# V's P7 and P4 products move both parts of W as one 512-column operand into whole banks; three other users of banks move over

### Which function is being tuned?

```python
output = x @ w                       # 256x512 @ 512x512, the V of the kernel
q, k   = x @ wq, x @ wk
alpha  = q @ k.T                     # 256x256
alpha  = maximum(alpha, 0) * (adj != 0)
alpha  = softmax(alpha, axis=1)      # over the first of the two node axes
y      = x + alpha @ output
out    = (y - mean(y)) / sqrt(var(y) + 1e-5)
```

### Which lines change?

W's two parts become one tensor `w_parts`, in which for each block and each k the 256 columns of the high part are followed by the 256 of the low part. In V's P7 and P4 the matmuls x_hi*w_hi and x_hi*w_lo become one matmul of 512 columns, whose two halves land in the two halves of one bank (bank_y[:, c]); x_lo*w_hi stays a matmul of 256 columns, into the first half. `sum_v` of A22 and of A21 therefore adds two halves of 512 elements a partition, one after the other, instead of one. V now takes both banks of bank_y, so T's P7 and P4 go to the banks of the scores (except in the first group) and b's output rows to o_bank[0], bank_y[0], bank_y[1], o_bank[0]. The waits follow the banks, and in the vector engine's group `split_b(i + 1, A12)` moves behind `split_v(b, A12)`.

```diff
@@ -120,8 +120,9 @@
         g_hi = sb("g_hi", [P, 7, 2, N], F32R)
         g_lo = sb("g_lo", [P, 7, 2, N], F32R)
-        w_hi = sb("w_hi", [P, 7, 2, N], F32R)
-        w_lo = sb("w_lo", [P, 7, 2, N], F32R)
+        w_parts = sb("w_parts", [P, 7, 2, 2, N], F32R)
+        w_hi, w_lo = w_parts[:, :, :, 0], w_parts[:, :, :, 1]
         neg_mean = sb("neg_mean", [P, R])
         square_sum = sb("square_sum", [P, R])
         var_eps = sb("var_eps", [P, R])
@@ -169,12 +170,16 @@
         chain = ctx.enter_context(nc.psum_tensor("chain", [P, 2, 2, N], F32))
         bank_y = ctx.enter_context(nc.psum_tensor("bank_y", [P, 2, 2, N], F32))
         bank_z = bank("bank_z")
-        chain_v, y_v = chain[:, :, 0], bank_y[:, 1]
+        chain_v = chain[:, :, 0]
         o_bank = [bank(f"o_bank{i}") for i in range(3)]
         s_bank = o_bank[1:]
+        ob_bank = [o_bank[0][:], bank_y[:, 0], bank_y[:, 1], o_bank[0][:]]
         g_bank = [o_bank[0][:], o_bank[1][:], o_bank[2][:], bank_y[:, 1]]
         v0_bank = [bank_y[:, 0], o_bank[0][:], o_bank[1][:], o_bank[0][:]]
@@ -201,6 +206,8 @@
         t_filled, t_copied, t_summed, c12_copied = sem("t_filled"), sem("t_copied"), sem("t_summed"), sem("c12_copied")
         v_filled, v_copied, v_summed = sem("v_filled"), sem("v_copied"), sem("v_summed")
+        v_half_summed = sem("v_half_summed")
         t_hi_ready, t_lo_ready = sem("t_hi_ready"), sem("t_lo_ready")
         v0_filled, v_hi_ready, v_lo_ready = sem("v0_filled"), sem("v_hi_ready"), sem("v_lo_ready")
         s_filled, o_filled, half_filled = sem("s_filled"), sem("o_filled"), sem("half_filled")
@@ -223,7 +230,7 @@
         LAST_HALVES = [(A22, 2, 1), (A22, 3, 1), (A21, 2, 0), (A21, 3, 0)]
-        last_to = [o_bank[2][:, 1], bank_y[:, 0, 1], chain[:, 0, 0], chain[:, 1, 0]]
+        last_to = [o_bank[2][:, 1], bank_z[:, 1], chain[:, 0, 0], chain[:, 1, 0]]
@@ -353,8 +360,8 @@
             def t_half(i, c, pairs, to=None):
                 if to is None:
-                    to = {P2: bank_z[:, pairs], P7: bank_y[:, c, pairs],
-                          P4: bank_y[:, c, pairs]}.get(i, chain[:, c, pairs])
+                    to = {P2: bank_z[:, pairs], P7: s_bank[c][:, pairs],
+                          P4: s_bank[c][:, pairs]}.get(i, chain[:, c, pairs])
                 xh, xl = left_parts(i)
                 u, b, cols = LEFT[i], G_PLACE[RIGHT[i]], slice(c * P, (c + 1) * P)
                 for k in range(2):
@@ -364,10 +371,18 @@
                 last.then_inc(t_filled, 1)
             def v_half(i, c, slot):
-                to = {P2: bank_z[:, c], P7: y_v[:, c], P4: y_v[:, c]}.get(i, chain_v[:, c])
                 xh, xl = left_parts(i)
                 u, b, rows = LEFT[i], W_PLACE[RIGHT[i]], slice(c * P, (c + 1) * P)
-                opens = i == P1 or (i in (P2, P7) and c == 0)
+                if i in (P7, P4):
+                    for k in range(2):
+                        nc.tensor.matmul(bank_y[:, c], xh[:, slot, u, k, rows], w_parts[:, b, k],
+                                         start=(i == P7 and k == 0), stop=False, skip_group_check=True)
+                        last = nc.tensor.matmul(bank_y[:, c, 0], xl[:, slot, u, k, rows], w_hi[:, b, k],
+                                                start=False, stop=(k == 1 and closes(i)), skip_group_check=True)
+                    last.then_inc(v_filled, 1)
+                    return
+                to = bank_z[:, c] if i == P2 else chain_v[:, c]
+                opens = i == P1 or (i == P2 and c == 0)
                 for k in range(2):
                     last = add_chunk(to, (xh[:, slot, u, k, rows], xl[:, slot, u, k, rows]),
                                      (w_hi[:, b, k], w_lo[:, b, k]), k == 0 and opens, k == 1 and closes(i), True)
@@ -393,6 +408,8 @@
                 both = slice(0, 2)
                 xs_split(S3)
+                pe.wait_ge(added, 8 * i - 6)
                 t_half(P7, 0, both)
                 pe.wait_ge(v_lo_ready, 8 * i - 4 + V_AT[1][A12])
@@ -403,7 +420,7 @@
                 pe.wait_ge(v_summed, V_SUMS * (2 * i - 2) + 2)
                 x_split(A12)
                 t_half(P2, 0, both)
-                pe.wait_ge(v_summed, V_SUMS * (2 * i - 2) + 3)
+                pe.wait_ge(added, 8 * i - 5)
                 t_half(P7, 1, both)
                 sum_taken(1)
                 t_half(P2, 1, both)
@@ -453,10 +470,10 @@
                 xs_split(S3)
                 pe.wait_ge(v_lo_ready, 1)
-                t_half(P7, 0, both)
+                t_half(P7, 0, both, bank_y[:, 0])
                 pe.wait_ge(gt_summed, 8)
-                t_half(P7, 1, both)
+                t_half(P7, 1, both, bank_y[:, 1])
                 pe.wait_ge(t_copied, 1)
                 pe.wait_ge(gt_lo_ready, G_ORDER.index(T2) + 1)
                 xs_split(S2)
@@ -477,9 +494,9 @@
                 pe.wait_ge(t_summed, 3)
                 pe.wait_ge(gt_lo_ready, G_ORDER.index(D4) + 1)
                 pe.wait_ge(a_lo_ready[1], A_LO[1][A22])
-                t_half(P4, 0, both)
+                t_half(P4, 0, both, bank_y[:, 0])
                 pe.wait_ge(t_summed, 4)
-                t_half(P4, 1, both)
+                t_half(P4, 1, both, bank_y[:, 1])
             def fill_v(p, slot, first=False):
@@ -581,12 +598,11 @@
             def fill_s_a(i):
+                pe.wait_ge(t_summed, T_SUMS * i + 6)
                 pe.wait_ge(t_lo_ready, 8 * i + T_LO[0][A12])
-                pe.wait_ge(added, 8 * i - 2)
                 fill_scores(0, 0)
                 pe.wait_ge(a_lo_ready[0], 4 * i + A_LO[0][A21])
                 pe.wait_ge(t_lo_ready, 8 * i + 4)
-                pe.wait_ge(added, 8 * i - 1)
                 fill_scores(0, 1)
             def fill_first_s():
@@ -626,9 +642,12 @@
                         pe.wait_ge(added, R * p)
                     for n in range(M):
+                        if M * g + n == 1:
+                            pe.wait_ge(v_summed, V_SUMS * (p - 1) + 3)
                         if M * g + n == 3:
                             pe.wait_ge(added, R * p + 1)
-                        fill_row(M * g + n, o_bank[(M * g + n) % 3][:])
+                        fill_row(M * g + n, ob_bank[M * g + n])
             def fill_first_o():
@@ -680,6 +699,8 @@
                 fill_t(i)
                 fill_o_b(i)
                 fill_s_a(i)
+                pe.wait_ge(added, 8 * i - 1)
                 fill_v(2 * i, 0)
                 fill_s_b(i)
                 fill_o_a(i)
@@ -1118,7 +1139,10 @@
                 dve.wait_ge(t_copied, COPIES * i + COPIED[copied] + c + 1)
                 dve.wait_ge(t_filled, HALVES * i + (T_FIRST if first else T_DONE)[product, c])
                 part = parts[:, BLOCK_AT[u], c]
-                bank = bank_y[:, c] if u != A11 else o_bank[0][:] if first and c else bank_z[:]
+                if u == A11:
+                    bank = o_bank[0][:] if first and c else bank_z[:]
+                else:
+                    bank = bank_y[:, c] if first else s_bank[c][:]
                 nc.vector.tensor_tensor(part, part, bank, ALU.add).then_inc(t_summed, 1)
             def sum_v(p, u):
@@ -1126,7 +1150,12 @@
                 dve.wait_ge(v_copied, COPIES * (p - 1) + COPIED[copied] + 2)
                 dve.wait_ge(v_filled, HALVES * (p - 1) + V_DONE[product, 1])
                 part = parts[:, BLOCK_AT[u], :, 0]
-                nc.vector.tensor_tensor(part, part, bank_z[:] if u == A11 else y_v, ALU.add).then_inc(v_summed, 1)
+                if u == A11:
+                    nc.vector.tensor_tensor(part, part, bank_z[:], ALU.add).then_inc(v_summed, 1)
+                else:
+                    nc.vector.tensor_tensor(part, part, bank_y[:, :, 0], ALU.add).then_inc(v_half_summed, 1)
+                    dve.wait_ge(v_half_summed, 2 * (p - 1) + {A22: 1, A21: 2}[u])
+                    nc.vector.tensor_tensor(part, part, bank_y[:, :, 1], ALU.add).then_inc(v_summed, 1)
             def split_t_a(i, u):
                 dve.wait_ge(t_hi_ready, 8 * i + T_HI[0][u])
@@ -1235,13 +1264,13 @@
                 sum_t(i, A21, 1)
                 split_t_a(i, A12)
                 normalise(y, 0, 0)
-                residual(z, i - 1, 1, 0)
-                residual(z, i - 1, 1, 1)
+                residual(z, i - 1, 1, 0, ob_bank[0])
+                residual(z, i - 1, 1, 1, ob_bank[1])
                 normalise(y, 0, 1)
                 normalise(y, 0, 2)
-                residual(z, i - 1, 1, 2)
+                residual(z, i - 1, 1, 2, ob_bank[2])
                 split_t_a(i, A21)
-                residual(z, i - 1, 1, 3)
+                residual(z, i - 1, 1, 3, ob_bank[3])
                 normalise(y, 0, 3)
                 means(z)
@@ -1302,9 +1331,9 @@
                     means(a)
                     sum_v(b, A22)
                     sum_v(b, A11)
-                    split_b(i + 1, A12)
                     invert(b)
                     split_v(b, A12, V_AT[1])
+                    split_b(i + 1, A12)
```

### What does the profiler show before the change?

How to read it: one execution, slowest core, us unless ns; L and a number is a source line. 1 busy time by engine, 2 the same in 40 slices (tenths; PEclk the granted TensorE clock), 3 DMA queues, 4 the chain that set the end, 5 groups by cost and what they waited for, 6 DMA issues and landing times.

```text
span 519.0 us, 9822 instructions
## 1 busy us (share of the span) xinstructions
PE 510.6 (98%) x3206; PEld 464.0 (89%) x3206; DVE 379.1 (73%) x744; ACT 330.9 (64%) x756; POOL 263.4 (51%) x199
## 2 busy tenths in 40 slices
PE   8999999999999999999999999999999999999995
PEld 7779998899989998899988999889998999889994
DVE  6997855776848677586866778577684866757586
ACT  6855756386763857649474586638676385764677
POOL 1799884339535377145651486433953537610011
PEclk9999999999999999999999999999999999999998
DMA  8412151044520626025350342405342061501426
GB/s 291 175 61 83 67 182 58 20 124 163 178 84 20 221 62 242 20 61 182 116 203 20 125 139 110 175 20 151 132 179 84 20 222 61 202 1 35 168 90 235
DMA packets 30367, 62.05 MB, mean 120 GB/s; under 512 B 2064, under 2 KB 2320, under 8 KB 30352
## 3 DMA queue, kind: packets, MB, share of 16 engines
q1 hardware_dynamic: 30064, 61.48, 34.7%
q10 hardware_dynamic: 288, 0.39, 0.2%
HBM read 45.09 MB, written 16.78 MB: 119 GB/s over the span
## 4 chain that ended last, share of the span: by engine, by line
PE 95%; DMA 1%; SPq 1%; DVE 1%; issue 1%; ACT 0%; POOLq 0%; POOL 0%; DVEq 0%; ACTq 0%
PE o_bank L339 12%; PE o_bank L340 12%; PE o_bank L341 12%; PE chain L339 11%; PE chain L341 11%; PE chain L340 11%; PE bank_y L339 6%; PE bank_y L340 6%; PE bank_y L341 6%; PE bank_z L341 3%; PE bank_z L340 3%; PE bank_z L339 3%; DMA xn<-in_w 1%; SPq L293 0%; SPq L289 0%
## 5 line engine op out<-in xcount | busy, mean ns | idle before, releaser
L1560 POOL TENSOR_TENSOR s_lo<-xs,s_hi 128x512 fp32r<-128x512 f32 x56 | 76.4, 1378 | 36.7 <-ACT s_hi L727 36.7
L1555 POOL TENSOR_TENSOR a_lo<-xt,a_hi 128x512 fp32r<-128x512 f32 x42 | 57.5, 1375 | 61.3 <-ACT a_hi L719 61.3
L339 PE MATMUL o_bank<-t_hi,a_hi 128*128 128x256 f32 x256 | 72.5, 283 | 0.0
L340 PE MATMUL o_bank<-t_lo,a_hi 128*128 128x256 f32 x256 | 72.4, 283 | 0.0
L341 PE MATMUL o_bank<-t_hi,a_lo 128*128 128x256 f32 x256 | 72.4, 283 | 0.0
L1565 POOL TENSOR_TENSOR rstd<-var_eps,minus_half 128x4 f32<-128x4 f32 x14 | 14.2, 1017 | 92.6 <-DVE var_eps L1202 92.6
L750 ACT COPY parts<-chain 128x256 f32<-128x256 f32 x90 | 33.2, 369 | 43.3 <-PE chain L341 42.1
L1122 DVE TENSOR_TENSOR parts<-parts,bank_y 128x512 f32<-128x512 f32 x32 | 22.0, 688 | 41.9 <-ACT parts L736 25.8
L1551 POOL TENSOR_TENSOR xs<-xt 128x512 f32<-128x512 f32 x28 | 36.8, 1325 | 27.9 <-DMA xt<-in_x_t 27.9
L339 PE MATMUL chain<-w_hi,s_hi 128*128 128x256 f32 x180 | 50.9, 283 | 0.0
L340 PE MATMUL chain<-w_lo,s_hi 128*128 128x256 f32 x180 | 50.9, 283 | 0.0
(11 more groups left out here) (209 smaller groups left out, 1648.6 us busy)
## 6 DMA issues: line engine op xcount, KB each, us to landing
xn<-in_x SPq DMA_DIRECT2D x16, 1024.0 KB, 5.2
xt<-in_x_t SPq DMA_DIRECT2D x60, 256.0 KB, 3.1
out<-xn SPq DMA_DIRECT2D x14, 1024.0 KB, 5.3
adj<-in_adj_t SPq DMA_DIRECT2D x16, 512.0 KB, 4.8
xn<-in_wq_t SPq DMA_DIRECT2D x4, 256.0 KB, 4.0
xn<-in_w SPq DMA_DIRECT2D x4, 256.0 KB, 6.9
out<-xn SPq DMA_DIRECT2D x2, 512.0 KB, 3.1
parts<-in_wk_t SPq DMA_DIRECT2D x3, 256.0 KB, 4.5
```

Of the source, the lines that this page charges most:

```text
L339: nc.tensor.matmul(dst, a[0], b[0], start=first, stop=False, skip_group_check=shared)
L340: nc.tensor.matmul(dst, a[0], b[1], start=False, stop=False, skip_group_check=shared)
L1555: nc.gpsimd.tensor_tensor(a_lo[:, slot, u], xt[:, u], a_hi[:, slot, u].bitcast(F32), ALU.subtract).then_inc(a_lo_ready[slot], 1)
L1560: nc.gpsimd.tensor_tensor(s_lo[:, slot, s], xs[:, s], s_hi[:, slot, s].bitcast(F32), ALU.subtract).then_inc(s_lo_ready[slot], 1)
```

### How long did it take before?

| what | value |
|---|---|
| time, median of 3 | 521.08 us |
| time of the profiled execution | 520.78 us |
| its span | 519.0 us |
| TensorE (PE) busy | 510.6 us, 98% |
| weight loads (PEld) busy | 464.0 us, 89% |
| VectorE (DVE) busy | 379.1 us, 73% |
| ScalarE (ACT) busy | 330.9 us, 64% |
| GpSimd (POOL) busy | 263.4 us, 51% |
| TensorE's share of the chain that ended last | 95% |
| granted TensorE clock, mean | 0.997 |

### What did the forecast say?

TensorE's matmul stream was taken to bound the kernel: 120 x 0.013 = 1.55 us shorter, with new waits put at nothing, gives 521.08 - 1.55 = 519.5 us, range 518.9 to 520.7.

### What happened to the run time?

The kernel now needs 1.2% more time.

The changed kernel takes 527.54 us (median of 4 runs, 527.39 to 527.85) against 521.03 us before: a ratio of 1.0125, 95% interval 1.011 to 1.0139, so 6.5 us slower. The profiled execution has a span of 525.7 us, before 519.0.

What follows compares the result with a forecast made beforehand.

Steps and rivals of the forecast that it cites:

- the added 20.7 us of VectorE: A second sum for A22 and A21 in each of 15 pairs, 30 x 0.69 us; likeliest no new waits of TensorE.
- That the stream bounds the kernel, and gets shorter: TensorE, busy 510.6 of 519.0 us, sets the time; 120 merged places in V's P7 and P4 save 1.55 us.
- The price of a merged matmul: In V's P7 and P4, one 512-column matmul replacing two of 256 columns saves 0.013 us.
- The margin at P4: In b's V, both sums of A22 end near 320.2, some 0.6 us before P4 at 320.89, so no wait.
- The second T and the last output rows: T's P1, about 323.9, follows split_v's ScalarE wait at 321.71; the last V's second sum falls in VectorE's idle time.
- VectorE's share: VectorE's busy share over the kernel goes from 73% to about 77% with the second sums.
- The strongest way to be slower: A22's second sum late in every V: P4 waits 0.2 us in 15 pairs, about 522.5 us; slower overall 0.09.

### Why was the prediction wrong?

It said: TensorE's stream gets 1.55 us shorter, the added 20.7 us of VectorE cost nothing, 519.5 us, 74% for faster. Measured: 527.5 us, far outside of 518.9 to 520.7.

**The main cause** is the second sum that VectorE has to do for V's P7 and P4. It turns VectorE from an engine with a margin into the one that P4 of b's V waits for: 0.98 us and a slow restart of 0.1 us, in each of the loop's first six groups, 6.5 us. With the second sums left out and all else of the change kept, the kernel took 520.3 us, against 520.83 before.

**That the stream bounds the kernel, and gets shorter: right in direction.** TensorE was busy for 98% of the span and had no waits between first and last stage. With no second sums the changed kernel was 0.5 us faster (0.1 to 1.1 by the interval).

**The price of a merged matmul: mis-sized by two.** It was taken as 2 x 0.1198 - 0.2267 = 0.013 us, with the 0.2267 from a stream made of 512-column matmuls alone. Between matmuls of 256 columns the 512-column one takes 0.236 us to its successor; a pair of the two takes 0.354 us over the trace, three of 256 took 0.360. That is 0.006 us, 0.7 us for 120 places instead of 1.55.

**The margin at P4: the step that failed.** The prediction laid the second sum of b's A22 behind the first, at the time that the first had before, and found 0.6 us to spare. It read this in one group, one of the two roomiest: in the kernel before, the sum starts 6.6 to 7.1 us after the start of V of b, which leaves only 0.1 us in the tightest of six groups. That P4 need not wait for b's own second sum was still right: with the second sum kept for b's pairs and left out for a's, P4 waited in no group, and the kernel took 521.47 us. What it left out is what a's second sum, 22 us earlier, does to the time at which b's sum starts. ScalarE's cast of a's A22 waits for it (1.16 us idle instead of 0.44), ScalarE's next casts for GpSimd come 0.75 us later, GpSimd runs without a gap for 10.7 us up to `rstd` (the rows' scale for the layer norm), and VectorE waits for `rstd` before it works down its list to b's sum. No engine in this path has slack that would take the 0.75 us up: ScalarE is busy 64% and GpSimd 51% on average, but not there. With the second sum kept for a's pairs only, b's P4 waited 0.25 us in each group, although b itself had one sum as before; the kernel took 522.31 us.

**An instruction that is held: not foreseen at all.** Being late by 0.77 us, VectorE's `means` (4 numbers a partition, right ahead of b's sum) comes to lie under an instruction of GpSimd, and lasts 1.04 us instead of 0.17. The parts add up: the sum starts 0.77 us later by the chain and 0.87 by the hold, less 0.1 of other small shifts, and the second sum ends 0.69 us later still. 2.2 us against a margin of 1.33 us (from the end of the one sum to P4's turn) leaves 0.9, and the trace has 0.98. It is a threshold rather than a sum: in the kernel before, `means` began 0.04 us ahead of GpSimd's instruction in one group, and once it begins behind it, GpSimd's end sets the start of the sum. In the changed kernel the sum starts 8.13 us after the start of V of b in all six groups, though `means` begins at 7.16 to 7.56. Moving `means` behind b's sums and splits, with the whole computation kept, took P4's waits from 5.9 to 0.5 us and the time to 524.48 us. That is 3.1 us less and not 5.4: 1.3 us came back as a new wait in T, and for the rest the cause stays open.

**The second T and the last output rows: overlooked.** T's first P1 of the loop starts 0.5 us late. It waits for `split_v` of A12, which ahead of the loop still lies behind `split_b`; the change swapped the two in the loop alone, and no run swapped them here too. A second sum stands in this path, and a hold: `split_b` takes 1.60 us under a GpSimd instruction in the changed kernel, and 0.68 us with the second sums in b's pairs alone, where P1 does not wait although this sum is there. Changed kernel, then that one:

```profile
73.22 1.60 DVE L1131 TENSOR_TENSOR a_lo<-xt,a_hi 128x512 fp32r<-128x512 f32 x1
```

```profile
73.54 0.68 DVE L1131 TENSOR_TENSOR a_lo<-xt,a_hi 128x512 fp32r<-128x512 f32 x1
```

The last output rows wait 0.9 us instead of 0.2 for `split_v` of the last V, which now lies behind one more sum. The prediction judged VectorE idle at the end of the kernel; the trace of the kernel before had already a hole of 0.2 us in TensorE after the last P4, which was read past. Together the two are 1.2 us. The whole account: 6.5 + 0.5 + 0.7 - 0.7 = 7.0 us, where the spans differ by 6.7.

**VectorE's share** was put at 77% and is 74%. Its busy time rose by 10.5 us for 30 sums of 0.69 us, because busy time counts holds too: the 45 splits of V from `parts` took 0.75 us each on average after the change and 1.05 us before.

**The strongest way to be slower was the right one**, "the second sum of A22 comes late and P4 waits", in six V of fifteen instead of every V, and with 1 us instead of 0.2. It was given far too small a chance: all ways to be slower together had 9%. Its total of 522.5 us missed as well, with fifteen waits of 0.2 us where there were six of 1.08 and 1.2 us elsewhere.

### What carries over to other kernels?

When work is added to an engine with 25% of idle time, the margin must be looked up at every place where the added work stands, and in every group and not in one, and followed through all engines that wait for it until it meets an engine that really waits. Here a delay of 0.7 us went VectorE, ScalarE, GpSimd, VectorE, TensorE over more than 20 us, and met its own second copy at the end. The price matters too: four merged matmuls make TensorE save 0.02 us, and VectorE spends 0.69 us on a sum for them. Such a change pays only where the other engine has room to spare at every one of these places.

### What did the runs show of the hardware?

A small VectorE instruction of the form TENSOR_SCALAR that starts while a GpSimd elementwise instruction runs does not end until that has ended. In the kernel before, `means` and the variances took 0.16 to 0.17 us in the 16 cases in which no GpSimd instruction ran when they began. In the other 13 they took 0.45 to 1.28 us and ended 0.02 to 0.03 us after the GpSimd instruction. They can be held by more than one: with the second sums in a's pairs alone, one `means` lasted 2.99 us, over three GpSimd instructions in a row. Two timelines of the kernel before, VectorE and GpSimd:

```profile
309.75 0.51 DVE L1202 TENSOR_SCALAR var_eps<-square_sum 128x4 f32<-128x4 f32 x1
```

```profile
308.94 1.29 POOL L1560 TENSOR_TENSOR s_lo<-xs,s_hi 128x512 fp32r<-128x512 f32 x1
```

The one ends at 310.26, the other at 310.23. The sums that add a bank of PSUM to SBUF are not held: with the second sums in b's pairs alone, both ran in 0.69 us from 319.19 on, under a GpSimd instruction from 319.01 to 320.31.

The Trainium skill says in "SBUF — State Buffer", section "SBUF: two separate sides", that VectorE and GpSimd share a pair of ports as an exclusive lock: VectorE needs it in its two-port modes, or for two SBUF inputs against a GpSimd instruction that reads SBUF, and whoever starts first keeps it for a whole instruction. The trace agrees, with 1.04 us for a `means` of 0.17 that began behind GpSimd, 0.17 us for one that began 0.02 us ahead of it, 1.60 us for a split with two SBUF inputs, and 0.69 us for sums that read one operand from PSUM. In which mode VectorE ran `means` is not in the traces.

A matmul of 512 columns cost 0.227 us in a stream of its own kind and 0.236 between matmuls of 256 columns, and the first matmul after a wait cost some 0.1 us more to its successor than the others.
